# TensorE transposes the identity while it waits; rows normalized in four groups instead of three, with two tiles transposed ahead of the projections

### Which function is being tuned?

```python
xn = (x - mean(x)) / sqrt(var(x) + 1e-5)
q_lat = rmsnorm(xn @ q_a_w);  ckv = xn @ kv_a_w
iq, ik, iw = xn @ idx_wq_w, xn @ idx_wk_w, xn @ idx_weights_w
mask = index_topk_mask(sum_n(iw * relu(iq @ ik.T)))
attn = softmax(where(mask, scores(q_lat, ckv), -inf)) @ v    # 32 heads
g = silu(xn @ W_base.T + b_base + top2_lora(xn))
out = x + (attn @ o_w) * g
```

### Which lines change?

The second group of rows, tiles 1 to 4, is split in two, tiles 1 and 2, and tiles 3 and 4; ScalarE takes tile 2 of the first of them instead of tile 3. TensorE transposes tiles 1 and 2 ahead of the projections, and ScalarE copies them out ahead of the projections' copy. Ahead of tile 0 TensorE transposes the identity 20 times into a PSUM bank that nothing reads at that time, and ahead of tile 1 another 24 times.

```diff
-        LN_GROUPS = ((0, 1), (1, 5), (5, 9))
-        LN_ACT = (3, 4, 7, 8)
+        LN_GROUPS = ((0, 1), (1, 3), (3, 5), (5, 9))
+        LN_ACT = (2, 4, 7, 8)
...
             deviation(1)
-            normed(3, 1)
-            normed(4, 1)
+            normed(2, 1)
+            transposed(1)
+            transposed(2)
+            deviation(2)
+            normed(4, 2)
 
             act.wait_ge(s_pj, 1)
             copy(pj[:, :], ps[:, 2, 0:NOWN]).then_inc(s_pjc, 1)
...
-            transposed(1)
-            transposed(2)
-            deviation(2)
             transposed(3)
             transposed(4)
-            normed(7, 2)
-            normed(8, 2)
+            deviation(3)
+            normed(7, 3)
+            normed(8, 3)
...
-            statistics(1, 5)
+            statistics(1, 3)
             variance(1)
             deviation(1)
             centre(1)
-            normed(1, 3)
-            statistics(5, 9)
+            normed(1, 2)
+            statistics(3, 5)
             variance(2)
             deviation(2)
             centre(2)
+            normed(3, 4)
+            statistics(5, 9)
+            variance(3)
+            deviation(3)
+            centre(3)
             normed(5, 7)
...
+            def keep_clock(n):
+
+                for _ in range(n):
+                    T.transpose(ps[:, 7, 0:P], ident[:, :], ident[:, :])
+
...
+            keep_clock(20)
             transposes(0)
+            keep_clock(24)
+            transposes(1)
+            transposes(2)
             own_projections()
-            for t in range(1, 5):
+            for t in range(3, 5):
                 transposes(t)
             index_keys(0)
```

### What does the profiler show before the change?

The page is one execution under the profiler, slowest core; times in us unless marked ns, Lnnn a source line. Parts: engine busy times, 40 slices in busy tenths (PEclk is TensorE's granted clock), DMA queues, the critical chain, the costliest instruction groups (busy, mean ns, idle before and its releaser), DMA issues.

```text
span 194.5 us, 4097 instructions; the slowest of 8 cores (192.2 to 194.5 us)
## 1 busy us (share of the span) xinstructions
PE 175.3 (90%) x1455; PEld 138.4 (71%) x1455; DVE 152.0 (78%) x365; ACT 128.0 (66%) x280; POOL 49.3 (25%) x54
## 2 busy tenths in 40 slices
PE   0259879999999999989899899999999999999993
PEld 0136448998888999966233689898987897789662
DVE  2595763526999999999999746988799799989753
ACT  2134544216888276959989889799986877478610
POOL 8000000000000062199899265551800000000000
PEclk9999999999999999999999999999999999999999
DMA  5999982999998029989533030000000000000001
GB/s 164 200 327 292 352 298 64 306 391 335 292 297 317 20 32 302 239 313 270 228 120 126 27 107 19 0 2 3 3 2 0 3 0 0 5 0 3 2 3 54
DMA packets 7668, 26.83 MB, mean 138 GB/s; under 512 B 1248, under 2 KB 2528, under 8 KB 6496
## 3 DMA queue, kind: packets, MB, share of 16 engines
q1 hardware_dynamic: 7648, 26.56, 43.0%
HBM read 26.17 MB, written 0.39 MB: 137 GB/s over the span
## 4 chain that ended last, share of the span: by engine, by line
PE 80%; ACT 9%; DMA 5%; DVE 2%; issue 2%; SPq 1%; ACTq 0%
PE ps L956 69%; PE ps L1194 9%; DMA wearly<-in_wown 5%; ACT Qh L496 2%; ACT treg L496 2%; ACT ireg L619 1%; PE ps L981 1%; ACT treg L614 1%; PE ps L1214 1%; DVE Sm L899 1%; ACT Wc L496 1%; DVE pairw L940 0%; SPq L311 0%; DVE m L862 0%; ACT treg L660 0%
## 5 line engine op out<-in xcount | busy, mean ns | idle before, releaser
L496 ACT ACTIVATE treg<-ps 128x384 f16<-128x384 f32 (+4 forms) x56 | 26.8, 501 | 9.5 <-PE ps L1194 6.1
L899 DVE CUSTOM_DVE_ANT_0 Sm<-ps,xreg 128x128 f32<-128x128 f32 (+7 forms) x32 | 24.0, 752 | 6.3 <-PE ps L956 4.5
L660 ACT ACTIVATE treg<-Sm,nmax 128x128 f32<-128x128 f32 (+7 forms) x32 | 24.7, 772 | 4.3 <-PE ps L1194 3.7
L922 DVE TENSOR_TENSOR treg<-ps,treg 128x384 f16<-128x384 f32 (+3 forms) x48 | 25.8, 546 | 1.3 <-ACT treg L496 1.2
L1194 PE MATMUL ps<-ident,treg 128*128 128x128 f32 x144 | 22.5, 277 | 0.2 <-ACT treg L660 0.2
L956 PEld LDWEIGHTS ps<-Vhl,treg 128*128 128x128 f16 x432 | 17.3, 98 | 5.5 <-issue 4.4
L956 PE MATMUL ps<-Vhl,treg 128*128 128x64 f16 x432 | 19.7, 193 | 0.5 <-DVE On L907 0.5
L867 DVE MAX8 top<-acc 128x8 f32<-128x1024 f32 x16 | 19.6, 1226 | 0.5
L869 DVE MATCH_REPLACE8 acc<-top,acc 128x1024 f32<-128x1024 f32 x16 | 19.3, 1209 | 0.0
L956 PE MATMUL ps<-KTh,Qh 128*128 128x512 f32 (+3 forms) x48 | 19.1, 398 | 0.0
L956 PE MATMUL ps<-KTl,Qh 128*128 128x512 f32 (+3 forms) x48 | 17.7, 369 | 0.0
(11 more groups left out here) (176 smaller groups left out, 355.7 us busy)
## 6 DMA issues: line engine op xcount, KB each, us to landing
ireg<-in_iqw SPq DMA_DIRECT2D x4, 1024.0 KB, 16.5
hreg<-in_headw SPq DMA_DIRECT2D x4, 1024.0 KB, 10.6
ireg<-in_vow SPq DMA_DIRECT2D x5, 576.0 KB, 10.9
spare<-in_vow SPq DMA_DIRECT2D x5, 576.0 KB, 14.0
xreg<-in_x SPq DMA_DIRECT2D x4, 512.0 KB, 9.3
pairw<-in_pairw SPq DMA_DIRECT2D x4, 512.0 KB, 12.3
hreg<-in_vow SPq DMA_DIRECT2D x3, 576.0 KB, 6.7
xreg<-in_WbT SPq DMA_DIRECT2D x1, 1024.0 KB, 13.8
```

Source lines behind the costliest of these rows:

```text
L496: return nc.scalar.activation(out, in_, ACT.Copy)
L660: nc.scalar.activation(Pr[i % 2][:, 0:n], Sm2[i % 2][:, 0:n], ACT.Exp, bias=nmax[:, i:i + 1], scale=-1.0, accum_out=den[:, i:i + 1]).then_ ...
L899: V.tensor_tensor_reduce(Sm2[i % 2][:, 0:n], src, mrep[:, mask_at(b):mask_at(b) + n], -SCALE, 3.0e38, ALU.add, ALU.min, nmax[:, i:i + 1]). ...
L922: V.tensor_tensor(PTl[:, n % NBUF, 0:nb * P], ps[:, BANK["turn", n], 0:nb * P], PTh[:, n % NBUF, 0:nb * P], ALU.subtract).then_inc(s_lo, 1)
```

### How fast was the old version?

| | us |
|---|---|
| time, median of 3 runs | 196.95 |
| profiled execution: its own time | 196.34 |
| profiled execution: span of its slowest core, core 4 | 194.5 |
| spans of the eight cores | 192.2 to 194.5 |
| TensorE busy | 175.3 (90%) |
| VectorE busy | 152.0 (78%) |
| ScalarE busy | 128.0 (66%) |
| TensorE's share of the chain of waits that ended last | 80% |
| wait for `wown` in that chain | 5% |
| identity built on GpSimd (core 4), start and length | 1.17, 0.29 |
| `ikw` on core 4: issued at, issue to landing | 3.5, 12.8 |
| start of the projections, and of the first index keys, core 4 | 11.97, 20.21 |
| the same, core 0 | 11.02, 18.55 |
| the same, core 7 | 11.55, 18.69 |

### Faster or slower?

Faster: a run takes 1.3% less time than it did.

The changed kernel takes 193.97 us (median of 6 runs, 193.57 to 194.72) against 196.63 us of the kernel before (median of 6 runs beside them). The ratio is 0.9873, 95% interval 0.9853 to 0.9893: by this ratio 2.5 us or 1.3% faster.

The account below looks back on a forecast made before the run. TensorE was taken as the bound, early and from the second index keys on. Clock 2.4 us plus moved tiles gave up to 3.9, less 0.6: about 3.3 us won, 193.7 us, range 192.6 to 195.5.

Parts of the forecast that it names:

- What bounds the kernel, and that a gain there reaches the end: TensorE's chain of waits runs unbroken for 26.15 us from 27.04; time won before the index keys reaches the end nearly whole.
- The projections run at half rate, and identity transposes cure it: TensorE's projections run at 1.2 GHz after idling; identity transposes in the gaps cut 4.96 to about 2.5 us.
- The terms add up: Clock 2.4 us, tiles 1 and 2 moved ahead 1.25 and some of 0.34: up to 3.9, less 0.6 lost.
- The new group of tiles is normalized by about 11 us, while TensorE still waits for its weights: Tiles 1 and 2, ahead of the projections, are ready within TensorE's wait for weights, which lasts until 11.97 us.
- all other cores' keys start 1.5 us earlier before the change: On the other cores the index keys already start 1.5 us earlier, so those cores have less to win.
- The extra reciprocal root on VectorE and the weights of the keys: Another root chain before tiles 5 to 8 costs about 1 us; weights landing near 16.3 hold the keys until 16.6.
- The way to slower, identity transposes that stay at the low rate: Identity transposes ahead of the projections stay at 0.27 us each: projections 3.7 us later, 200.6 us; slower given 0.04.

### Why was the prediction right, and where its sum was off?

The forecast was 193.7 us, 3.3 us faster, in a range of 192.6 to 195.5; measured were 193.97 us and a ratio of 0.9873 (0.9853 to 0.9893), some 2.5 us.

- **What bounds the kernel, and that a gain there reaches the end.** Right. The forecast took the stretch of TensorE behind the second index keys as unbroken. From there to the end each core takes 167.3 to 167.5 us in both kernels, and the slowest core's second keys start at 24.59 instead of 27.04 us.
- **The projections run at half rate, and identity transposes cure it.** Right. They last 2.52 us on the mean of the cores instead of 4.42. With the regrouping alone and no identity transposes they lasted 4.06 us. The Trainium skill, in "TensorE: Matmul & The Clock Gate", section "What's actually happening", says that the default state is throttled and activity releases the throttle; this case's trace agrees: on core 1 the identity transposes start 0.21 us apart until 5.4 us and 0.11 us apart from 7.2 us on.
- **The terms add up (2.4 us from the clock, the rest from moving tiles 1 and 2 ahead).** This failed as an account, although the total came out near. The 2.4 us were read from one core, whose projections ran at half rate to their end; on six of the eight the last ones already ran at full rate before the change, and the mean gain was 1.90 us. Each part alone is worth little: the identity transposes alone 0.2% (ratio 0.9977, interval to 1.0000), the regrouping and order alone 0.5% (0.9953), both 1.3%. The forecast let the faster projections move the keys; the old order of ScalarE would not have allowed it. There the square root for tiles 5 to 8 stood ahead of the copies of tiles 3 and 4 and waited for the last rows, so with the identity transposes alone the keys started at 18.0 to 18.4 us on seven cores, after up to 2.67 us of idleness on TensorE. On four cores the clock then fell to 0.50 and the first keys took 5.37 us instead of 3.67. With that one square root moved behind the two copies, the keys started at 16.42 to 17.52 us on every core that kept its clock in the projections. The regrouping does this as a side effect: the square root that now stands there is that of tiles 3 and 4. No step of the forecast named this wait, so that its total came out near is in part luck.
- **The new group of tiles is normalized by about 11 us, while TensorE still waits for its weights.** Right on three cores, wrong on five. On core 4, the one that the forecast was read from, tiles 1 and 2 are transposed from 10.08 us and TensorE then waits 1.09 us more for the weights; its second keys moved from 27.04 to 23.70 us, the 3.3 us of the forecast. On the five others the projections start behind the transposes, 1.0 to 1.7 us after their weights. On four of these the rows landed at 7.5 to 8.2 us, against 5.7 on core 4, and the weights at 10.4 to 11.1, against 12.2; on the fifth, core 6, the identity transposes took longer (below). On core 1, which became the slowest, the rows landed at 8.16 us, tile 1 was normalized at 11.79, the weights had landed at 11.1, and the projections started at 12.76. The mean start moved from 11.33 to 12.28 us, of which later weights explain only 0.1, and the sum put this at nothing. Nor did all other cores' keys start 1.5 us earlier before the change, as the forecast took from two of them: core 1's started at 19.44 us against 20.21. From there to the first keys the mean fell from 7.69 to 4.53 us, 1.90 of it in the projections and 1.26 in what stands around them; that makes 3.16, less the 0.95 of the later start 2.21 us.
- **The extra reciprocal root on VectorE and the weights of the keys.** Both were named, and both are seen: cores 0 and 4 wait about 1.1 us for the weights of the keys and start them at 16.6 and 16.8 us, against the 16.6 that was worked out; the slowest core waits for VectorE, whose next groups follow back to back, and the mean gain shrinks from 2.21 us at the first keys to 1.94 at the second. With four of the five small instructions of each root left out the second keys started 0.78 us earlier on the mean, and cores that kept their clock had spans of 190.4 us on the mean against 191.4, which shows that the chain holds them. The three timed runs, 194.19 to 195.03 us, were not faster: in each the longest core had lost the clock for a time (mean clock 0.991).
- **The way to slower, identity transposes that stay at the low rate.** It happened on one core in part. Core 6 of the profiled execution kept the low rate until 10.3 us. At that rate its identity transposes start 0.21 us apart, not the 0.27 us by which this way was priced. Its second group of them, and the stretches (window, us, TensorE busy and count, granted clock, DMA share, GB/s):

```profile
7.94 3.93 PE L993 MATMUL ps<-ident 128*128 128x128 f32 x24
...
9.50:10.50 1.00, 1.00 (x7) 1.00 0.78 282
10.50:11.50 1.00, 1.00 (x12) 1.00 0.97 391
```

  These 24 took 3.93 us instead of 2.78. Tile 1, normalized at 10.51, was transposed from 11.70, and ScalarE stood waiting:

```profile
12.34 1.08 ACT L496 ACTIVATE treg<-ps 128x512 f32<-128x512 f32 x2 [1.44 <-PE ps L987]
```

  The cost was about 1 us there, with the weights landed at 11.6 us and the projections started at 12.58; the projections at full rate behind it more than paid for it, with the second keys at 24.39 us against 25.73 before.

The main cause of the measured gain: TensorE keeps 2.4 GHz through the projections, 1.90 us on the mean, and the regrouping lets that reach the keys, by taking the wait for the last rows out of ScalarE's order. Tiles 1 and 2 ahead of the projections do one thing more. In the profiled execution of the changed kernel TensorE idled 1.1 us at most right ahead of its projections, and no core fell back to half rate; with the identity transposes alone and the square root moved it waited up to 2.28 us, and three cores fell back. The protection is not complete. In the two slowest of the six runs of the changed kernel, 194.55 and 194.72 us, the longest core had a mean clock of 0.991 and a span of 192.8 or 192.9 us, so it had lost the clock somewhere; no trace shows where.

### What carries over to other kernels?

Before keeping an engine's clock up, follow the gain one step further: find the in-order engine that hands over the next work, and look for an instruction of a later group that stands ahead of it. A transition from half to full rate is worth its microseconds only if nothing behind it waits for something else, and a new idle stretch behind it can lose the clock again. Filler work needs room: when the clock rises late, the filler itself takes longer and delays what is already ready. And read such a plan on every core: on four of these eight cores the rows landed later and the weights earlier than on the one that was read. No run varied the numbers 20 and 24, so it is not shown that as many are needed.

### What did the runs show of the hardware?

- The record of the granted clock missed the low rate at the start. On core 4 of the kernel before it reads 1.00 from 12 to 17 us, while the projections' matmuls of 344 columns start 0.59 us apart and the keys' of 512 columns 0.44 us apart. With the identity transposes alone it did show 0.50 later on, with keys of 5.37 us. The Trainium skill, "TensorE: Matmul & The Clock Gate", section "Seeing it yourself", warns that such trace events have been seen to be unreliable; the spacing of the instructions is the safer reading.
- The same instructions from the same start, 1.52 us, reached the full rate at different times. The first 20 identity transposes took 3.90 to 4.53 us on the eight cores of the changed kernel, and only core 6 still started them 0.21 us apart at 9 us.
- Near 2 us of idleness the outcome was not settled. With the identity transposes alone, cores 2 and 4 waited 1.97 and 2.06 us and ran their projections in 2.58 us, core 7 waited 2.01 us and took 4.27. With the changed kernel's reciprocal root shortened core 0 waited 2.44 us and still took 2.58. The fall can also come after the wait is over: with the square root moved, core 6 waited until 12.1 us, and its granted clock was 0.86 from 12 to 13 us and 0.50 from 13 to 14, with TensorE busy throughout the second stretch.
